# Moving the first group's row maxima and its FFN input into the last batch, and the second half of them beside its own exponentials

### Which function is being tuned?

```python
x = x + L0_attn(layernorm(x)) + L0_ffn(layernorm(x))      # linear attention, spiking FFN
xn = layernorm(x)

# L1 attention: q, k after rms norm, projection and rope; 16 heads, dh = 8
scores = jnp.einsum('bthd,bshd->bhts', q, k) / jnp.sqrt(jnp.float32(dh))
causal = jnp.triu(jnp.full((seq, seq), -jnp.inf), k=1)
weights = jax.nn.softmax(scores + causal, axis=-1)
attn = jnp.einsum('bhts,bshd->bthd', weights, v).reshape(b, seq, d) @ Wo

# L1 FFN: fp4_linear quantises both of its inputs
h = jax.nn.silu(fp4_linear(xn, w_gate)) * fp4_linear(xn, w_up)
x = x + attn + fp4_linear(h, w_down)
```

### What was edited?

- The first 16 units of group 0 (row blocks 0 to 3) and its FFN input are made inside the stretch of batch 3 alone. Their scores go to two PSUM banks, `PD` and the first of `PB`. So do their split, turn and transfer.
- The other 16 units are made in group 0's own first four steps (5, 5, 3 and 3), followed there by the first 8 units of group 1; the other 24 of group 1 are spread over steps 4 to 11 by `FSHARE`.
- The low parts of batch 3's second half are made by GpSimd inside group 0, a third after each of the masks of steps 0, 1 and 2; `split_m(0, 1)` follows at step 3, where `turn_m(0, 1)` is now too.
- The stacks of groups 0 and 1 are loaded after batch 0's parts are stored. The constant rows of the third stack come by three transfers out of the first stack, where GpSimd wrote them before.
- In every group but the first, VectorE's addition of the FFN's output goes to step 6, from step 5.
- Small scratch tiles are laid out in another order, and `low_parts` is divided into three functions of the same operations.

```diff
...
+
+        OWN = CT * HG
+        LEAD = 8
+        own_of = [range(OWN + sum([5, 5, 3, 3][:k]), OWN + sum([5, 5, 3, 3][:k + 1])) for k in range(CT)]
+        first_of, u, spent = [range(0)] * CT, LEAD, 0
+        FSHARE = [12, 4, 7, 4, 10, 11, 9, 6]
+        total = sum(tb + 2 for tb, _ in UNITS[LEAD:])
+        for k in range(NS - CT):
+            n0 = u
+            while u < EARLY and (spent + (UNITS[u][0] + 2) / 2) * sum(FSHARE) <= total * sum(FSHARE[:k + 1]):
+                spent += UNITS[u][0] + 2
+                u += 1
+            first_of.append(range(n0, u))
+        assert u == EARLY
+
+        def units_in(n, k):
+
+            if n == NG - 1:
+                return []
+            if n > 0:
+                return [(n + 1, u) for u in units_of[k]]
+            own = [(0, u) for u in own_of[k]] if k < CT else []
+            return own + [(1, u) for u in (range(LEAD) if k == CT - 1 else first_of[k])]
+
...
+
+        def max_rows(n, u):
+
+            if n == 0 and u < OWN:
+                return PD[:, :] if u % 2 else PB[:, 0, :]
+            return PA[:, :, :].rearrange("p a b -> p (a b)")[:, 512 * max_bank(u):]
...
+            for b in range(B - 1):
+                store_parts(b)
+                if b == 0:
+                    sp.wait_ge(stacks_set, 2)
+                    sp.wait_ge(parts_out, 1 + 96 * NCH)
+                    load_stack(0, 0)
+                    sp.wait_ge(stage_in, 96)
+                    load_stack(1, 1)
+
...
+            load_m(0, 0, 0)
             store_parts(B - 1)
...
-                    sp.wait_ge(stacks_set, 4)
-                if not (isinstance(n, int) and n + 2 >= NG):
+                    load_m(n, par, 1)
+                    sp.wait_ge(parts_out, 1 + 96 * NCH * B)
+                    for dst, src, row in ((qst[2], qst[0], 6 * D), (kst[2], kst[0], 6 * D), (kst[2], kst[0], KA)):
+                        end = KA if row < KA else P
+                        sp.dma_start(dst[row:end, :, :], src[row:end, :, :]).then_inc(third_set, 16)
+                    sp.wait_ge(third_set, 48)
+                if n + 2 < NG:
...
+                if a is None:
+                    pe.wait_ge(stage_in, 96)
+                    pe.wait_ge(drive_ready, 1 + NCH * B)
+                    for u in range(8):
+                        score_max(0, 0, u)
...
+                    if a is None:
+                        for u in range(8, 10):
+                            score_max(0, 0, u)
...
                         pe.wait_ge(v0_taken, 1 + 2 * NCH * (a + 1))
+                    if a is None:
+                        for u in range(10, 14):
+                            score_max(0, 0, u)
                     v1(b, 0)
                     qk1(b, 0, 1)
+                    if a is None:
+                        for u in range(14, OWN):
+                            score_max(0, 0, u)
...
                     qk1(b, 1, 0)
+                if a is None:
+                    turn_m(0, 0)
+                    turn_xq(0)
...
-            pe.wait_ge(stage_in, 96)
-            for u in range(EARLY):
-                score_max(0, 0, u)
-                if u == 19:
-                    turn_m(0, 0)
-            pe.wait_ge(mT_ready, 1)
-            turn_xq(0)
...
+            batches(pe, pe_batch)
+
+
+            phase1_over(pe)
...
-                    if e == 4:
+                    if e == 4 and not first:
...
-                        pe.wait_ge(mT_ready, 2 * n + 2)
+                        if first:
+                            pe.wait_ge(gu_taken, 1)
+                        else:
+                            pe.wait_ge(mT_ready, 2 * n + 2)
                         gate_up(n, 1)
+                    if e == BEFORE[CT] - 1 and first:
+                        pe.wait_ge(gu_taken, 2)
+                        turn_m(0, 1)
...
-                        pe.wait_ge(gu_taken, 3 * n + 2)
+                        if first:
+                            pe.wait_ge(mT_ready, 2)
+                        else:
+                            pe.wait_ge(gu_taken, 3 * n + 2)
...
-                    units = () if final else units_of[k]
+                    units = units_in(n, k)
                     for p in range(PIECES[k]):
 
                         score(n, par, k, p)
-                        turn = units[len(units) * p // PIECES[k]:len(units) * (p + 1) // PIECES[k]]
-                        for u in turn:
+                        for m, u in units[len(units) * p // PIECES[k]:len(units) * (p + 1) // PIECES[k]]:
                             if u == 0:
-                                pe.wait_ge(stage_in, 96 * (n + 2))
-                            score_max(n + 1, (par + 1) % NST, u)
+                                pe.wait_ge(stage_in, 96 * (m + 1))
+                            score_max(m, m % NST, u)
...
                     take_xa(b, 1)
+                    if a is None:
+                        act.wait_ge(xq_turned, 1)
+                        take_m(0, 0)
+                        take_xq(0)
...
                 act.wait_ge(m_turned, 2 * n + c + 1)
...
+                if k == 0:
+                    act.wait_ge(parts_out, 1 + 96 * NCH * B)
...
                         take_gu(n, 0)
-                    if p == 5:
+                    if p == (BEFORE[CT] - 1 if first else 5):
...
+                if a is None:
+                    pool.wait_ge(num_ready, 1 + NCH * B)
+                    norm_x(0)
+                    fill_v(range(2))
+                    load_v(0, 0)
...
                     norm_k(a, 1)
+                if a is None:
+                    end_x(0)
+                    split_m(0, 0)
+                    norm_x(1)
                 if b is not None:
...
-                if b is not None:
+                if b is not None and a is not None:
                     low_parts(b, 1)
...
+                    if first and k == 0:
+                        low_difference(B - 1, 1)
+                    if first and k == 1:
+                        low_sum(B - 1, 1)
+                    if first and k == 2:
+                        low_rest(B - 1, 1)
+                    if first and k == 3:
+                        split_m(0, 1)
+                        pool.wait_ge(parts_ready, 1 + 2 * NCH * B)
+                        fill_v((2,))
                     if k == 3 and not final:
...
-            norm_x(0)
-            end_x(0)
-            norm_x(1)
-            split_m(0, 0)
-            pool.wait_ge(parts_out, 1 + 96 * NCH * B)
-            fill_stacks((2,), 2)
-            nc.gpsimd.memset(vg[2][:, :, :, :], 0.0).then_inc(stacks_set, 1)
-            pool.wait_ge(stacks_set, 5)
-            nc.gpsimd.memset(vg[2][:, :, :, D:D + 1], 1.0).then_inc(stacks_set, 1)
-            pool.wait_ge(stacks_set, 6)
-            split_m(0, 1)
...
+            def rotate(b, c, between=None):
...
+                    if z == 0 and between is not None:
+                        between()
...
+                if a is None:
+                    for u in range(4):
+                        fp4_x(0, u)
+                        row_max(0, u)
...
+                if a is None:
+                    for u in range(4, 8):
+                        if u <= X_STEPS:
+                            fp4_x(0, u)
+                        row_max(0, u)
...
+                if a is None:
+                    for u in range(8, 14):
+                        row_max(0, u)
+                    rotate(b, 0, lambda: [row_max(0, u) for u in range(14, OWN)])
+                elif b is not None:
...
-            for i in range(X_STEPS + 1):
-                fp4_x(0, i)
-            for u in range(EARLY):
-                row_max(0, u)
...
-                    if k == 5 and not first:
+                    if k == 6 and not first:
...
-                    units = () if final else units_of[k]
+                    units = units_in(n, k)
                     for z in range(max(len(units), 2)):
                         if z < len(units):
-                            u = units[z]
-                            if u % 16 == 0:
-                                dve.wait_ge(m_split, 2 * n + u // 16 + 1)
-                            row_max(n + 1, u)
+                            m, u = units[z]
+                            if u % 16 == 0 and m > 0:
+                                dve.wait_ge(m_split, 2 * m + u // 16 - 1)
+                            row_max(m, u)
 
                         for _ in range(2):
...
```

More of the change, by code:

```diff
@@ L226, in build @@
         ro = w2([CT, HG])
+        fax, fsx, frx = w2([XB]), w2([XB]), w2([XB])
+        fah, fsh, frh = w2([HB]), w2([HB]), w2([HB])
         xf = w2([FT, C])
@@ L238, in build @@
         hT = w2([FT, IB, P])
-        fax, fsx, frx = w2([XB]), w2([XB]), w2([XB])
-        fah, fsh, frh = w2([HB]), w2([HB]), w2([HB])
         assert w2.at <= qkr_at
@@ L316, in build @@
         stage_in = sem("stage_in")
+        third_set = sem("third_set")
         vg_ready = sem("vg_ready")
@@ L363, in build @@
         FFN_LINKS = X_STEPS + H_STEPS
```

(82 more changed lines are left out.)

### What did one profiled run look like?

The page is one execution under the profiler, slowest core; times in us unless marked ns, Lnnn a source line. Parts: engine busy times, 40 slices in busy tenths (PEclk is TensorE's granted clock), DMA queues, the critical chain, the costliest instruction groups (busy, mean ns, idle before and its releaser), DMA issues.

```text
span 947.6 us, 14530 instructions
## 1 busy us (share of the span) xinstructions
PE 767.7 (81%) x4843; PEld 390.7 (41%) x4843; DVE 718.0 (76%) x1748; ACT 494.2 (52%) x996; POOL 461.6 (49%) x677
## 2 busy tenths in 40 slices
PE   2649768777752799898898998888999989889887
PEld 1437546454541133343433433434344334343354
DVE  5795896969732988778788787787877877878733
ACT  0333324325201066666666766766666667666663
POOL 5422373453627445545455446455554564555422
PEclk9889979979967589999999999999999999999999
DMA  6100011020131222021020220220201202200002
GB/s 199 33 1 1 1 34 34 1 68 0 34 67 54 47 35 35 2 35 26 10 35 6 31 36 2 34 33 4 35 16 21 36 1 35 35 2 1 2 24 67
DMA packets 26905, 27.79 MB, mean 29 GB/s; under 512 B 3024, under 2 KB 20304, under 8 KB 26704
## 3 DMA queue, kind: packets, MB, share of 16 engines
q1 hardware_dynamic: 26832, 26.87, 14.1%
HBM read 18.08 MB, written 8.39 MB: 28 GB/s over the span
## 4 chain that ended last, share of the span: by engine, by line
PE 54%; DVE 18%; ACT 15%; issue 10%; POOL 3%; DVEq 0%; ACTq 0%; POOLq 0%
PE PC L780 14%; PE PB L755 11%; ACT area L1137 8%; PE PA L744 8%; PE PD L804 4%; PE PD L823 3%; PE PA L625 2%; PE PA L633 2%; ACT area L1087 2%; DVE area L1510 2%; DVE area L1478 2%; DVE PA L1612 2%; PE PA L587 1%; ACT area L1116 1%; PE PD L815 1%
## 5 line engine op out<-in xcount | busy, mean ns | idle before, releaser
L1612 DVE CUSTOM_DVE_ANT_0 PA<-PA,strip 128x896 f32<-128x896 f32 (+7 forms) x512 | 378.0, 782 | 65.7 <-PE PA L744 61.6
L1137 ACT ACTIVATE area<-PB 128x512 f32<-128x512 f32 (+1 forms) x512 | 284.8, 587 | 155.3 <-PE PB L755 154.9
L755 PE MATMUL PB<-area 99*128 99x512 bf16 (+3 forms) x768 | 216.6, 331 | 51.4 <-ACT area L1137 28.8
L744 PE MATMUL PA<-area 96*128 96x512 bf16 (+3 forms) x768 | 201.2, 338 | 30.7 <-DVE area L1612 28.3
L755 PEld LDWEIGHTS PB<-area 99*128 99x128 bf16 x768 | 66.4, 97 | 179.2 <-ACT area L1137 103.3
L1324 POOL TENSOR_SCALAR_AFFINE_SELECT area<-area 128x256 f32<-128x256 f32 x160 | 64.5, 407 | 130.8 <-ACT area L1137 129.5
L780 PE MATMUL PC<-area 128*32 128x512 f32 (+2 forms) x1152 | 126.2, 541 | 0.0
L744 PEld LDWEIGHTS PA<-area 96*128 96x128 bf16 x768 | 70.9, 99 | 100.6 <-DVE area L1612 60.4
L1324 POOL TENSOR_SCALAR_AFFINE_SELECT cossin<-cossin 128x512 f32<-128x512 f32 (+1 forms) x64 | 44.2, 691 | 121.1 <-ACT cossin L1137 121.1
L561 PE MATMUL PC<-ident,area 128*128 128x128 f32 x128 | 22.8, 307 | 68.0 <-DVE area L1510 37.6
L1612 DVE DVE_READ_ACCUMULATOR2_ANT area<- 128x1 f32 x512 | 73.0, 143 | 0.0
(11 more groups left out here) (154 smaller groups left out, 1298.9 us busy)
## 6 DMA issues: line engine op xcount, KB each, us to landing
qparts<-area SPq DMA_DIRECT2D x24, 128.0 KB, 2.4
kparts<-area SPq DMA_DIRECT2D x24, 128.0 KB, 2.4
area<-qparts SPq DMA_DIRECT2D x16, 192.0 KB
area<-kparts SPq DMA_DIRECT2D x16, 192.0 KB
x_all<-in SPq DMA_DIRECT2D x4, 512.0 KB, 4.1
area<-qparts SPq DMA_DIRECT2D x16, 128.0 KB
area<-kparts SPq DMA_DIRECT2D x16, 128.0 KB
out<-area SPq DMA_DIRECT2D x8, 256.0 KB, 2.3
```

The source lines that it names most:

```text
L744: last = mm(PA[:, max_bank(u) + s0 // 512, 0:sw], qst[par][0:KA, j, tb * P:(tb + 1) * P], kst[par][0:KA, j, s0:s0 + sw], start=True, stop= ...
L755: last = mm(PB[:, (BEFORE[k] + p) % 2, h * w:(h + 1) * w], kst[par][0:KM, HP[k] * p + h, s * P:(s + 1) * P], qst[par][0:KM, HP[k] * p + h, ...
L1137: av(probs[k % SLOTS][:, hp * p:hp * (p + 1), off:W], PB[:, (BEFORE[k] + p) % 2, 0:hp * w].rearrange("p (h t) -> p h t", h=hp), ACT.Exp).t ...
L1612: v.tensor_tensor_reduce(scores, scores, strip[:, T - w:T], 1.0, -3.4e38, ALU.add, ALU.max, mx[:, tb // CT, tb % CT, j:j + 1]).then_inc(ma ...
```

### How fast was the old version?

| | before |
|---|---|
| time, median of 3 runs (lowest to highest) | 949.14 us (948.04 to 951.09) |
| the profiled execution: its own time, and its span | 949.35 us, 947.6 us |
| busy share of the span: TensorE, VectorE, ScalarE, GpSimd | 81%, 76%, 52%, 49% |

### What was predicted before the run?

The prediction took the 41 us without exponentials between the phases as the cost: group 0 starts 36.5 us earlier, 14 us are given back, net 22.5 us, plus 1 us for the addition. It forecast 925.5 us, between 916 and 934.

### What happened to the run time?

The edit cost 5.1% of the run time.

The changed kernel takes 1006.45 us (median; 990.59 to 1008.87) against 948.59 us (947.43 to 951.09): a ratio of 1.051 (95% interval 1.038 to 1.064). It is slower. Its executions differ in the mean granted clock, from 0.929 in the shortest to 0.908 in the longest.

The account below looks back on a forecast made before the run.

Parts of the forecast that it names:

- the addition's move: Groups after the first: moving the FFN addition takes up to 2.8 us of VectorE's idle time each, counted as 1 us in all.
- The strongest way to the other side: TensorE stands at late scores: last batch 15 us longer, group 0 65 us, addition 0.5 us per group; 956 us; slower 0.04.
- The growth of the opening: Within the slower case: the last batch grows by 15 us and group 0 takes 65 us.
- The opening: Between batch 3 and group 0: start moves up some 36.5 us, group 0 gives back 14, net gain 22.5 us.
- The last batch was to end 4.5 us later: Batch 3: about 9 us of VectorE work only partly fits into waits, so rotation ends 4.5 us later, about 297.
- The first half of group 0: Holds 17.1 us of its own maxima, then their split, turn and transfer (about 5 us, partly covered): estimated 22.5 us.
- The second half: Group 0's second half carries 24 units of group 1 and the FFN steps on VectorE: estimated 29 us.
- 17.1 us for the 16 maxima: Group 0's first half: VectorE time for its second 16 units, taken from the kernel before's trace.
- GpSimd's low parts and the third stack's transfers: Beside the opening and group 0: both lie beside the other work and set nothing.

### Why was the prediction wrong?

**The main cause.** Moving VectorE's addition of the FFN's output from step 5 to step 6 costs more than all the rest of the change gains. With this one line put back the changed kernel takes 938.05 us instead of 1006.45; with this one line alone the kernel before takes 1002.39 us instead of 949.4. In 14 groups TensorE stands idle for 2.40 us at the turn that waits for the addition, and about that wait its clock is granted at 0.50 for some 6.8 us. A group takes 42.65 us instead of 37.67, and 14 times the difference is 70 us, of the 72 between the profiled executions (1008.73 and 936.57 us).

**The step that failed: the addition's move was counted as a gain of 1 us, because it takes away idle time of VectorE while the chain runs through TensorE and ScalarE.** The row of the kernel before said that VectorE stood 2.8 us per group ahead of the addition. I took that as the cost of the old place. It did go (44.5 us of idle time became 5.7), but it had cost nothing: it was VectorE being early for something that another engine needs soon. The question I didn't put to the trace was who waits for the addition and how long it could. The answer stood there: the addition ended at 426.26 us and TensorE's turn started at 427.75, a slack of 1.5 us. Ahead of the new place stand 2.4 us of FP4 steps (0.89 + 0.89 + 0.18 + 0.43) and a maximum. Counted from the start of the product that it needs, the addition ended 2.07 us later in the kernel before and ends 6.06 us later at the new place. With the addition behind the maximum but ahead of the FP4 steps it ended 3.70 us later, TensorE's wait was gone and the kernel took 940.51 us. So the maximum used up the slack, and the FP4 steps make the wait. That VectorE wasn't on the chain in the kernel before told nothing of whether it would be after.

**What the forecast left out altogether: the clock.** About half of the loss is not the wait. When TensorE was given products to make while it waited, the turn came just as late, but the granted clock stayed at 1.00, a group took 40.28 us instead of 42.65, and the kernel 974.26 us instead of 1006.45. So the clock costs 2.4 us for each of the 14 waits, and the remaining 2.6 us a group are the late turn. The Trainium skill, page "TensorE: Matmul & The Clock Gate", section "Part 1: The HAM clock gate", says that "the default state is throttled, and activity releases the throttle"; the traces agree: 0.50 about the idle 2.40 us, 1.00 when the same 2.40 us held 2.21 us of products. The spread of the changed kernel's times, from 990.59 to 1008.87 us, goes with the clock: its mean granted clock runs from 0.929 down to 0.908 as the time goes up. Why it differs from execution to execution was not tried.

**The rival that was named.** The strongest way to the other side had the later addition in it, at 0.5 us a group and 956 us in all, beside a last batch and a group 0 that grew. That the later addition would hold the groups was right, though its price was ten times too low and the clock was not in it. The growth of the opening wasn't needed for the loss: the opening gained.

**The opening: right way, half the size.** Forecast were 22.5 us from it; with the addition back at step 5 the kernel is 11.4 us faster than before (949.4 - 938.05), and its trace has group 1 start at 357.9 us against 370.7 (in both, 15.8 us ahead of that group's first product for the FFN's output). Term by term, from that trace:

- The last batch was to end 4.5 us later. The rotation ends at 296.6 us against 292.5, so 4.1. Right in this trace; in the three other traces with this opening it ends 4.4, 5.7 and 7.6 us later, the last in the changed kernel itself.
- The first half of group 0 was to take 22.5 us from there. It takes 31.1 us, to the first score of the second half at 327.67. This term was mis-sized. The rows below show where it goes.
- The second half was to take 29 us, and takes 30.2. In all four traces with this opening the two halves take 30.9 to 31.3 and 30.1 to 30.3 us.

VectorE, from the end of the rotation, and then TensorE in the first half, with the addition at step 5:

```profile
295.36 1.23 DVE L1574 TENSOR_TENSOR area<-area 128x1024 f32<-128x1024 f32 x1
298.13 0.83 DVE L1697 CUSTOM_DVE_ANT_0 PA<-PA,strip 128x640 f32<-128x640 f32 x1 [1.54 <-PE PA L795]
...
300.62 0.83 DVE L1697 CUSTOM_DVE_ANT_0 PA<-PA,strip 128x640 f32<-128x640 f32 x1 [1.60 <-PE PA L795]
...
320.11 0.14 DVE L1697 DVE_READ_ACCUMULATOR2_ANT area<- 128x1 f32 x1
```

```profile
297.75 2.02 PE L855 MATMUL PD<-w_gu,area 128*128 128x512 f32 x2
...
311.37 1.92 PE L855 MATMUL PD<-w_gu,area 128*128 128x192 f32 x4
...
321.63 2.96 PE L831 MATMUL PC<-area 128*32 128x512 f32 x16
324.42 0.39 PE L815 MATMUL PD<-identb,area 128*12 128x128 bf16 x4
...
327.67 0.61 PE L806 MATMUL PB<-area 99*128 99x512 bf16 x1 [2.86 <-DMA area<-area]
```

The forecast carried over 17.1 us for the 16 maxima, measured where VectorE did nothing else. In group 0 they take 22.1 us (298.13 to 320.25): two FFN products of 2.02 and 1.92 us stand between TensorE's scores, and VectorE waits 1.60 us behind the first and 1.54 behind the second; the FP4 steps of group 1 stand between the maxima. They start 1.5 us behind the rotation. After the last one come 7.4 us, where 5.4 were allowed: the turn of the maxima stands behind 2.96 us of attention products, and then the transfer ends a wait of 2.86 us. 1.5 + 5.0 + 2.0 us make up the shortfall. The mean granted clock from 296.6 to 328 us is 0.72, and TensorE's products are longer for it: the one of 2.02 us takes 1.08 us in group 1, at 1.00. How much of the 8.6 us is the clock and how much the order was not tried.

**What was to set nothing.** The forecast put GpSimd's low parts and the third stack's transfers at nothing. For the transfers that held: they are issued at 326.26 us, well ahead of group 2, and in the steady groups the time is 37.67 us with the opening as without it. For the low parts it did not quite hold: while GpSimd made them, two FP4 operations of VectorE that lie on the chain between the maxima took 0.42 and 1.33 us, where they took 0.17 and 0.42 us in the kernel before. That is 1.2 of the 8.6 us; no run moved the low parts away.

### What carries over to other kernels?

Idle time of an engine ahead of an instruction is not a reserve that a later place sets free. Before you move an instruction back, look up who waits for its result, compare its end with that reader's start, and hold the durations of what will now stand ahead of it against that slack. And where the reader is TensorE in a steady loop, look up the granted clock about each wait too: here a wait of 2.40 us cost 5.0 us a group, half of it by the clock. And test the line with the least to gain alone, since in a change of many parts it can decide the sign.

### What did the runs show of the hardware that was not expected?

- An idle stretch of 2.40 us, with 0.04 us of it busy, went with a granted clock of 0.50 for some 6.8 us in each of the 14 groups of the changed kernel; the fall came 1.3 us behind the stretch in every second group and some 0.6 us before its end in the others. With 2.21 us of products in that stretch the clock stayed at 1.00. In the kernel before with only the addition moved, about the same idle 2.40 us the clock was at 0.50 for some 3.4 us in 11 of 14 groups, and a group took 41.5 us for 42.65, so the length of the wait alone doesn't set the price.
- A VectorE operation took three times as long beside one of GpSimd. VectorE and GpSimd in group 0, with the addition at step 5:

```profile
306.71 1.33 DVE L1454 SCALAR_TENSOR_TENSOR area<-area 128x256 f32<-128x256 f32 x1
```

```profile
306.60 2.45 POOL L1267 TENSOR_TENSOR area<-area 128x512 f32<-128x512 bf16 x2
```

The same operation, which reads two inputs from SBUF, took 0.42 us between the phases of the kernel before. The Trainium skill, page "SBUF — State Buffer", section "Who interferes with whom", says that a VectorE instruction with two SBUF inputs contends with a GpSimd instruction that reads SBUF. This row agrees. With the addition behind the maximum the same operation started 1.0 us ahead of that GpSimd operation (307.19 against 308.21 us) and took 0.43 us; a GpSimd mask, which reads SBUF too, had started 0.09 us behind it and didn't lengthen it.
